# A graph network on one core: halved gates in the last group, a new order of the last steps, and more dummy transposes in the opening

### What does this kernel compute?

```python
h = relu(layernorm(x)); x = x + L0(h, adj, mask)   # relu(A_norm @ (h W^T + b))
h = relu(layernorm(x)); x = x + L1(h, adj)         # softplus(xn W_self + (I - A_norm) xn W_neigh)
h = relu(layernorm(x)); x = x + L2(h, adj)         # A_norm @ (h W) + b
h = relu(layernorm(x)); x = x + L3(h)
# L3:
x_conv = relu(bn2(conv17(relu(bn1(conv1(h))))) + h)
A = exp(-dist(s, s)); s = h @ w_se.T + b_se
x_nmp = A @ relu(h @ w_msg.T + b_msg)
gi = concat(x_conv, x_nmp) @ w_ih.T + b_ih
gh = h @ w_hh.T + b_hh
r = sigmoid(gi_r + gh_r); z = sigmoid(gi_z + gh_z)
n = tanh(gi_n + r * gh_n)
return (1 - z) * n + z * h
```

### What was edited?

The second block of dummy transposes grows from 64 to 90. For groups 28 to 32 the lists of steps of all engines get another order; on TensorE, for example, products whose operands are ready stand before `do_conv1(32)`. For group 32 alone, the r gate, the n gate, the blend, the output transposes, the last addition and the store run in two halves of 256 columns, the second half's transposes into another PSUM bank; the z gate gets its own Ln and Exp. Nothing of the computation is left out. The diff, without GpSimd's list, the reordered middle part of ScalarE's and VectorE's lists, and `do_lgr1`, `do_lgn1`, `do_lvn1` and `do_lot1`, which differ from their `0` twins only in columns (`GP // 2:GP`) and in the counts waited for:

```diff
@@ -342,6 +342,14 @@
                 for c in (S_A - P, S_B - P):
                     sp.dma_start(w_ms[:, 1, c:c + S_DIM], se_t).then_inc(S["loads_msg"], 16)
 
+            def do_lst0(n):
+                sp.wait_ge(S["x4_done"], n)
+                sp.dma_start(out_g[n - 1][:, 0:2], x4[:, (n - 1) % 2, 0:2]).then_inc(x_stored[(n - 1) % 2], 16)
+
+            def do_lst1(n):
+                sp.wait_ge(S["x4_done"], n + 1)
+                sp.dma_start(out_g[n - 1][:, 2:4], x4[:, (n - 1) % 2, 2:4]).then_inc(x_stored[(n - 1) % 2], 16)
+
 
             do_lda(1)
             do_ldx(1)
@@ -376,17 +384,18 @@
                 do_lda(k + 4)
                 do_ldb(k + 4)
                 do_st(k - 1)
+            do_ldb(32)
             do_ldx(32)
             do_lda(32)
-            do_ldb(32)
             do_st(27)
             do_st(28)
             do_st(29)
             do_st(30)
             do_st(31)
-            do_st(32)
+            do_lst0(32)
+            do_lst1(32)
             sp.wait_ge(S["x_stored_0"], 16 * NG // 2)
-            sp.wait_ge(S["x_stored_1"], 16 * NG // 2)
+            sp.wait_ge(S["x_stored_1"], 16 * (NG // 2 + 1))
 
 
...
@@ -741,6 +750,53 @@
             def do_whi5():
                 act.wait_ge(S["loads_gates"], 2 * 16)
                 nc.scalar.activation(w_hi[:, W_IH:W_IH + 6], w_raw[:, W_IH:W_IH + 6], ACT.Copy).then_inc(S["weights_hi"], 1)
+
+            def do_lgr0(n):
+                act.wait_ge(S["gr_done"], n)
+                act.wait_ge(S["rz_done"], n - 1)
+                nc.scalar.activation(ge[:, 0, 0:GP // 2], flat(GR)[:, 0:GP // 2], ACT.Exp, bias=gb[:, 0:1], scale=-1.0).then_inc(S["ge_done"], 1)
+                act.wait_ge(S["ge_done"], n)
+                nc.scalar.activation(ge[:, 0, 0:GP // 2], ge[:, 0, 0:GP // 2], ACT.Ln, bias=1.0).then_inc(S["ge_done"], 1)
+                act.wait_ge(S["ge_done"], n + 1)
+                act.wait_ge(S["rn_done"], n - 1)
+                nc.scalar.activation(rz[:, 0, 0:GP // 2], ge[:, 0, 0:GP // 2], ACT.Exp, scale=-1.0).then_inc(S["rz_done"], 1)
+
+            def do_lgn0(n):
+                act.wait_ge(S["vn_done"], n)
+                act.wait_ge(S["nq_done"], n - 1)
+                nc.scalar.activation(ne[:, 0:GP // 2], vn[:, 0:GP // 2], ACT.Exp, bias=gb[:, 3:4], scale=-2.0).then_inc(S["ne_done"], 1)
+                act.wait_ge(S["ne_done"], n)
+                nc.scalar.activation(ne[:, 0:GP // 2], ne[:, 0:GP // 2], ACT.Ln, bias=1.0).then_inc(S["nl_done"], 1)
+                act.wait_ge(S["nl_done"], n)
+                act.wait_ge(S["ot_done"], n - 1)
+                nc.scalar.activation(nq[:, 0:GP // 2], ne[:, 0:GP // 2], ACT.Exp, scale=-1.0).then_inc(S["nq_done"], 1)
+
...
+
...
+
+            def do_lzl(n):
+                act.wait_ge(S["gez_done"], n)
+                nc.scalar.activation(ge[:, 1], ge[:, 1], ACT.Ln, bias=1.0).then_inc(S["gl_done"], 1)
+                act.wait_ge(S["gl_done"], n)
+                act.wait_ge(S["zd_done"], n - 1)
+                nc.scalar.activation(rz[:, 1], ge[:, 1], ACT.Exp, scale=-1.0).then_inc(S["rz_done"], 1)
 
 
             do_bb(1)
...
@@ -1045,26 +1103,26 @@
             do_geln(31)
             do_rz(31)
             do_cshi(32)
+            do_hil(32)
             do_hir(32)
-            do_hil(32)
+            do_pea(32)
             do_peb(32)
-            do_pea(32)
+            do_nea(31)
+            do_neb(31)
+            do_msg(32)
             do_dlt(32)
             do_drt(32)
-            do_msg(32)
             do_ex(32)
-            do_nea(31)
-            do_neb(31)
+            do_nq(31)
             do_xnhi(32)
-            do_nq(31)
             do_xchi(32)
-            do_ger(32)
+            do_lgr0(32)
+            do_lgr1(32)
             do_gez(32)
-            do_geln(32)
-            do_rz(32)
-            do_nea(32)
-            do_neb(32)
-            do_nq(32)
+            act.wait_ge(S["zd_done"], 31)
+            do_lzl(32)
+            do_lgn0(32)
+            do_lgn1(32)
 
 
         @block.vector
@@ -1427,6 +1485,64 @@
                 for i in range(2):
                     last = nc.vector.tensor_tensor(bnb[:, i:i + 1], vec[:, 3 + 4 * i:4 + 4 * i], bnr[:, i:i + 1], ALU.subtract)
                 nc.vector.tensor_scalar(bns_n[:], bns[:, 1:2], -1.0, None, ALU.mult).then_inc(S["bn_scale"], 1)
+
+            def do_lvn0(n):
+                dve.wait_ge(S["rz_done"], n)
+                dve.wait_ge(S["gate_h_done"], n)
+                nc.vector.scalar_tensor_tensor(rn[:, 0:GP // 2], flat(GH[:])[:, 0:GP // 2], vec[:, 15:16], rz[:, 0, 0:GP // 2], ALU.add,
+                                               ALU.mult).then_inc(S["rn_done"], 1)
+                dve.wait_ge(S["rn_done"], n)
+                dve.wait_ge(S["gi_done"], n)
+                dve.wait_ge(S["ne_done"], n - 1)
+                nc.vector.tensor_tensor(vn[:, 0:GP // 2], flat(GI[:])[:, 0:GP // 2], rn[:, 0:GP // 2], ALU.add).then_inc(S["vn_done"], 1)
+
+            def do_lot0(n):
+                dve.wait_ge(S["nq_done"], n)
+                dve.wait_ge(S["ht_done"], n)
+                nc.vector.scalar_tensor_tensor(hd[:, 0:GP // 2], nq[:, 0:GP // 2], -2.0, flat(ht[:, (n - 1) % 2])[:, 0:GP // 2], ALU.mult,
+                                               ALU.add).then_inc(S["hd_done"], 1)
+                dve.wait_ge(S["hd_done"], n)
+                dve.wait_ge(S["rz_done"], n + 2)
+                nc.vector.scalar_tensor_tensor(zd[:, 0:GP // 2], hd[:, 0:GP // 2], 1.0, rz[:, 1, 0:GP // 2], ALU.add, ALU.mult).then_inc(S["zd_done"], 1)
+                dve.wait_ge(S["zd_done"], n)
+                dve.wait_ge(S["ot_psum"], n - 1)
+                nc.vector.scalar_tensor_tensor(flat(ot[:])[:, 0:GP // 2], nq[:, 0:GP // 2], 2.0, zd[:, 0:GP // 2], ALU.mult,
+                                               ALU.add).then_inc(S["ot_done"], 1)
+
+            def do_lx40(n):
+                dve.wait_ge(S["ot_psum"], n)
+                dve.wait_ge(x_stored[(n - 1) % 2], (n - 1) // 2 * 16)
+                nc.vector.scalar_tensor_tensor(x4[:, (n - 1) % 2, 0:2], XB[:, 0:2], -1.0, x3[:, (n - 1) % 4, 0:2], ALU.add,
+                                               ALU.add).then_inc(S["x4_done"], 1)
+
...
+
...
+
+            def do_lx41(n):
+                dve.wait_ge(S["ot_psum"], n + 1)
+                dve.wait_ge(x_stored[(n - 1) % 2], (n - 1) // 2 * 16)
+                nc.vector.scalar_tensor_tensor(x4[:, (n - 1) % 2, 2:4], XA[:, 2:4], -1.0, x3[:, (n - 1) % 4, 2:4], ALU.add,
+                                               ALU.add).then_inc(S["x4_done"], 1)
...
-            do_cvb(31)
             do_htlo(32)
+            dve.wait_ge(S["cva_done"], 31)
             do_xclo(31)
             do_x4(30)
+            do_c1lo(32)
             do_cs(32)
-            do_c1lo(32)
             do_mp(32)
+            do_rn(31)
             do_ssq(32)
             do_sq(32)
+            do_lor(32)
+            do_cslo(32)
             do_lol(32)
-            do_lor(32)
-            do_rn(31)
             do_vn(31)
             do_m3(32)
-            do_cslo(32)
-            do_xnlo(32)
             do_hd(31)
-            do_zd(31)
-            do_ot(31)
             do_hoq(32)
             do_cva(32)
             do_cvb(32)
+            do_xnlo(32)
             do_xclo(32)
+            do_zd(31)
+            do_ot(31)
+            dve.wait_ge(S["gi_done"], 32)
+            do_lvn0(32)
+            do_lvn1(32)
             do_x4(31)
-            do_rn(32)
-            do_vn(32)
-            do_hd(32)
-            do_zd(32)
-            do_ot(32)
-            do_x4(32)
+            do_lot0(32)
+            do_lot1(32)
+            do_lx40(32)
+            do_lx41(32)
 
 
         @block.tensor
@@ -2208,13 +2330,29 @@
                 for i in range(n):
...
@@ -2208,13 +2330,29 @@
                 for i in range(n):
                     nc.tensor.transpose(GZ[:, i % G], ident[:], ident[:])
 
+            def do_lotp0(n):
+                pe.wait_ge(S["ot_done"], n)
+                pe.wait_ge(S["x4_done"], n - 1)
+                pe.wait_ge(S["ht_hi_done"], n)
+                for g in (0, 1):
+                    last = nc.tensor.transpose(XB[:, g], ot[:, g], ident[:])
+                last.then_inc(S["ot_psum"], 1)
+
+            def do_lotp1(n):
+                pe.wait_ge(S["ot_done"], n + 1)
+                pe.wait_ge(S["x4_done"], n - 1)
+                pe.wait_ge(S["ht_hi_done"], n)
+                for g in (2, 3):
+                    last = nc.tensor.transpose(XA[:, g], ot[:, g], ident[:])
+                last.then_inc(S["ot_psum"], 1)
+
 
             do_warm(40)
             do_h0p(1)
             do_w0(1)
             do_warm(2)
             do_a0(1)
-            do_warm(64)
+            do_warm(90)
             do_z1p(1)
             do_warm(3)
             do_w1n(1)
@@ -2449,114 +2587,115 @@
                 do_dist(k + 2)
                 taps(tap_q, k + 2, 4, 8)
             do_w2(30)
```

(339 more changed lines are left out.)

39 lines of the change are left out of this document (17 added, 22 removed).

### What did one profiled run look like?

The page is one execution under the profiler, slowest core; times in us unless marked ns, Lnnn a source line. Parts: engine busy times, 40 slices in busy tenths (PEclk is TensorE's granted clock), DMA queues, the critical chain, the costliest instruction groups (busy, mean ns, idle before and its releaser), DMA issues.

```text
span 925.5 us, 19873 instructions
## 1 busy us (share of the span) xinstructions
PE 896.7 (97%) x6543; PEld 840.0 (91%) x6543; DVE 847.8 (92%) x3286; ACT 802.3 (87%) x1799; POOL 354.2 (38%) x302
## 2 busy tenths in 40 slices
PE   7779999999999999999999999999999999999995
PEld 7779999999999999999999999999999999999984
DVE  5899999999999999999999999999999999999654
ACT  3678989999999999999999989999999999998863
POOL 4344434443433444343344434344443434442210
PEclk9899999999999999999999999999999999999997
DMA  7400012112011221101112120111122021200000
GB/s 189 86 24 12 2 43 50 47 46 47 15 44 36 47 47 46 47 14 46 36 46 47 46 46 14 46 35 47 46 47 46 13 47 35 47 13 12 12 12 23
DMA packets 120968, 37.22 MB, mean 40 GB/s; under 512 B 70048, under 2 KB 120608, under 8 KB 120736
## 3 DMA queue, kind: packets, MB, share of 16 engines
q1 hardware_dynamic: 120864, 35.94, 16.6%
HBM read 27.54 MB, written 8.39 MB: 39 GB/s over the span
## 4 chain that ended last, share of the span: by engine, by line
PE 90%; DVE 3%; ACT 3%; SPq 1%; issue 1%; POOL 1%; DMA 1%; DVEq 0%; POOLq 0%; ACTq 0%
PE bank_conv L2040 12%; PE bank_conv L2042 11%; PE bank_conv L2041 11%; PE bank_c L2033 9%; PE bank_a L2033 6%; PE bank_a L2027 4%; PE bank_rb L2156 3%; PE bank_hn L2033 3%; PE bank_rb L2033 3%; PE bank_in L2033 3%; PE bank_z L2040 2%; PE bank_z L2042 2%; PE bank_z L2041 2%; PE bank_rb L2041 2%; PE bank_rb L2042 2%; PE bank_rb L2040 2%
## 5 line engine op out<-in xcount | busy, mean ns | idle before, releaser
L2040 PE MATMUL bank_conv<-c_hi,w_hi 128*128 128x264 f32 (+1 forms) x544 | 161.4, 297 | 0.2 <-issue 0.2
L2041 PE MATMUL bank_conv<-c_lo,w_hi 128*128 128x264 f32 (+1 forms) x544 | 156.1, 287 | 0.0
L2042 PE MATMUL bank_conv<-c_hi,w_lo 128*128 128x264 f32 (+1 forms) x544 | 155.8, 286 | 0.0
L2040 PEld LDWEIGHTS bank_conv<-c_hi,w_hi 128*128 128x128 f32 x544 | 102.6, 189 | 4.0 <-ACT pe_sb L641 0.8
L2041 PEld LDWEIGHTS bank_conv<-c_lo,w_hi 128*128 128x128 f32 x544 | 102.5, 188 | 4.1
L425 POOL TENSOR_TENSOR rsd<-pind,neg_half 128x8 f32<-128x8 f32 x32 | 52.6, 1643 | 139.3 <-DVE pind L1136 123.3
L2042 PEld LDWEIGHTS bank_conv<-c_hi,w_lo 128*128 128x128 f32 x544 | 102.6, 189 | 0.0
L2040 PE MATMUL bank_conv<-cs_hi,w_hi 128*128 128x256 f32 x288 | 85.1, 295 | 0.0
L1077 DVE BATCH_NORM_STATS2 st<-x 128x6 f32<-128x128 f32 x384 | 83.5, 280 | 1.2
L2041 PE MATMUL bank_conv<-cs_lo,w_hi 128*128 128x256 f32 x288 | 82.3, 286 | 0.0
L2042 PE MATMUL bank_conv<-cs_hi,w_lo 128*128 128x256 f32 x288 | 82.3, 286 | 0.0
(11 more groups left out here) (221 smaller groups left out, 3097.5 us busy)
## 6 DMA issues: line engine op xcount, KB each, us to landing
adj_in<-in_adj SPq DMA_DIRECT2D x32, 256.0 KB, 3.6
x_in<-in_x SPq DMA_DIRECT2D x32, 256.0 KB, 2.9
adj_b<-in_adj SPq DMA_DIRECT2D x128, 64.0 KB, 3.2
out<-x SPq DMA_DIRECT2D x32, 256.0 KB, 2.3
w_raw<-in_conv_t SPq DMA_DIRECT2D x1, 1088.0 KB, 6.7
w_raw<-in_ih_t SPq DMA_DIRECT2D x1, 384.0 KB, 8.2
w_raw<-in_hh_t SPq DMA_DIRECT2D x1, 192.0 KB, 6.2
b_bc<-in_rows SPq DMA_DIRECT2D x2, 64.0 KB, 3.3
```

The source lines that it names most:

```text
L2040: nc.tensor.matmul(dst, w_hi[:, w], hi, start=start, stop=False)
L2041: nc.tensor.matmul(dst, w_hi[:, w], lo, start=False, stop=False)
L2042: return nc.tensor.matmul(dst, w_lo[:, w], hi, start=False, stop=stop)
```

### What were the times without the change?

| what | value |
|---|---|
| time, median of 3 | 927.58 us (925.92 to 928.02) |
| time of the profiled execution | 927.28 us |
| its span | 925.5 us |
| TensorE (PE) busy | 896.7 us, 97% |
| VectorE (DVE) busy | 847.8 us, 92% |
| ScalarE (ACT) busy | 802.3 us, 87% |
| GpSimd (POOL) busy | 354.2 us, 38% |
| mean granted TensorE clock | 0.991 |

### What did the forecast say?

The prediction took TensorE to bound the kernel over most of the span; its terms, 1.7 + 1.5 + 2.7 = 5.9 us saved, gave 921.7 us, range 918.8 to 925.6.

### Did it help?

Change in run time: -0.68%.

The kernel with the change takes 920.35 us (median of four, 920.24 to 921.32), beside 926.81 us (925.92 to 928.02) for the kernel before: a ratio of 0.9932, 95% interval 0.9915 to 0.9949, or 6.3 us by the ratio. The profiled execution took 920.24 us, with a span of 918.5 us; before, these were 927.28 and 925.5. The two profiled executions thus lie 7.0 us apart, a little more than the 6.3: the one of before was longer than most of its kernel.

What follows compares the result with a forecast made beforehand.

Steps and rivals of the forecast that it cites:

- The opening: TensorE from 21.6 to 28 us: 90 dummies hold the clock, saving at most 2.6 us, counted as 1.7 us.
- The discount for the other engines: After the second dummy block: VectorE's and ScalarE's queues keep some of at most 2.6 us, leaving 1.7 us.
- The last groups: TensorE's last four groups: three ready gate products fill 1.53 us of idle before the last first-stage convolution, counted 1.5 us.
- The end: After the last r product: halves cut serial work from 11.3 to 9.7 us, r ends 1.15 us earlier; counted 2.7 us.
- the packing: Last four groups on TensorE: ready gate products placed in the 1.53 us of idle time, counted as 1.5 us.
- The strongest objection: Last four groups: reordered steps open new waits of 8 us together, ending at 930 us; chance of slower 0.04.

### Why was the prediction right, and where its terms were off?

The 6.3 us have three causes, and the largest is the opening, where 26 more dummy transposes kept TensorE's clock at 1.00 instead of 0.50. In the profiled executions, whose spans differ by 7.0 us (925.5 and 918.5), it adds up: 2.95 us from the opening (0.5 of it a chance lead from ahead of the dummies), 2.0 by which the last r product ends earlier through the new order, 1.55 in the serial end, and 0.5 from the last addition to the end of the span. Each part was also run without the others: the dummies alone gave 1.5 us, the halves alone 2.2, the order alone 0.7, and order with halves 3.5, by the ratios.

**The opening, counted as 1.7 us.** The step was: 64 dummies end at 21.6 us, the idle time of 3.48 us behind them costs the clock, 90 hold it, and VectorE and ScalarE keep a part of the 2.6 us that this could save at most. The mechanism is right. With 90 dummies the granted clock was 1.00 where it had been 0.50, and the product that took 2.07 us took 1.16. The size was too small: nothing was kept. Group 1's convolution came 2.85 us earlier, group 28's 2.95 us; less the 0.49 us that was there before z's transposes, the dummies brought 2.4 us in the trace. With the whole change, 90 dummies against 64 measured 920.35 against 923.02 us, 2.7 us. The discount for the other engines was an assumption that no row carried; the chain of waits of before went through TensorE's products all the way from 25 to 31 us.

The same dummies alone gave less, 925.12 us beside 926.63. The kernel before has a second place where the clock may fall, 1.53 us of idle time ahead of the last conv1. In the profiled execution with 90 dummies alone it did, to the lower level for about 3.6 us, and the lead on the kernel before shrank from 2.50 us at group 31 to 1.00 us at the last r product. With that hole filled as well, by 12 dummies, the longest time came down from 926.82 to 925.08 us and the median to 924.51, and executions with a mean granted clock below 0.995 became one of eleven instead of six. The change closes the same hole with real work. That protection was not in the prediction, which counted the hole as idle time only.

The page "TensorE: Matmul & The Clock Gate" of the Trainium skill says, in its Part 1 on the clock gate, that the point at which the clock steps up under load shifts from run to run. The traces show the like for the step down: with 64 dummies and the same opening the clock fell before z's transposes in three executions, each of another kernel of this document (1.12 us for the transposes), and only behind them in a fourth (0.66 us), where group 1 came 1.43 us earlier than in the kernel before; 0.35 us of that was there when the transposes began.

**The last groups, counted as 1.5 us.** The step was: three ready products fill the 1.53 us before the last conv1. They did, and its idle time is gone. But the new order made a new wait of 0.80 us for z1t at 857 us. Net, beyond the opening's lead, TensorE ended its last work 0.86 us earlier (2.0 for the first gate operation less 1.14 for what now stands behind the r product). So this term was 0.6 too large. The prediction saw the risk of new waits, but gave them no price in its likeliest case.

**The end, counted as 2.7 us.** The step was: half operations at 0.45 us make the serial end 9.7 us instead of 11.3, and the last r product stands 1.15 us earlier in TensorE's order. Measured: the halves took 0.42 to 0.49 us, the serial end was 9.76 us, and 1.14 us is one product of 0.70 and transposes of 0.44. This term was right to a tenth. Left out was the smaller last store, 0.5 us. Left out too was that the new order needs the halves: with the order alone and whole operations ScalarE waited 0.71 us for the z gate's product, the serial end grew to 12.12 us, and the kernel took 925.33 us beside 926.63, with an interval that ends at no change. With the halves alone it took 923.94 us, so they pay by themselves.

**The sum.** 5.9 us were forecast, 6.3 measured by the ratio. By the traces the terms are 2.4, 0.9 and 2.7 us, and with the store's 0.5, which was missing, 6.5. So two terms missed in opposite directions, the opening by 0.7 us too little (1.0 by the times) and the packing by 0.6 too much; that the sum came within 0.4 us is partly luck. The strongest objection, new waits of 8 us in the reordered groups, came to 0.80 us.

### What carries over to other kernels?

Where an opening stretch lies on the chain and all behind it is bound by one engine, a microsecond won there arrives at the end undiminished; here 2.85 us at 57 us were 2.95 us at 782 us. Look for every hole in TensorE's work that may cost the clock, also late ones: as long as one is open, the worth of closing another is measured with scatter (times of 924.16 to 926.82 us with the late hole open, 924.00 to 925.08 with it filled). Splitting the last tile's serial chain in halves pays as long as a half costs well under a whole operation (0.42 against 0.63 us), and what the first gate's halves cover may be put later on the engine before.

### What did the runs show that was not expected?

A hole of 1.53 us lowered TensorE's clock in one profiled execution and not in three others with the same instructions around it (886.76 us with products 0.43 us apart behind it; 889.26, 886.13 and 887.79 with 0.23). Its length alone doesn't decide.

The page "TensorE: Matmul & The Clock Gate" of the Trainium skill says, in its Part 4 on the PE-mode transpose, that transposes don't engage the full clock, as they don't count as busy in the same way. Here they do hold it: through 9.99 us in which TensorE ran nothing but 90 float32 transposes, and in the 1.67 us hole behind 77 of them, the granted clock was 1.00. The measurement decides. Whether transposes alone would also raise it from the lower level, no run here shows.
